# A second pair of PSUM banks for the scores of attention's first two heads, and an earlier place for ScalarE's function load

**Trace summary.** The page is one execution under the profiler, slowest core; times in us unless marked ns, Lnnn a source line. Parts: engine busy times, 40 slices in busy tenths (PEclk is TensorE's granted clock), DMA queues, the critical chain, the costliest instruction groups (busy, mean ns, idle before and its releaser), DMA issues.

```text
span 2325.9 us, 34021 instructions
## 1 busy us (share of the span) xinstructions
PE 2192.0 (94%) x11560; PEld 1798.5 (77%) x11560; DVE 1326.9 (57%) x1734; ACT 1067.0 (46%) x1597; POOL 995.1 (43%) x621
## 2 busy tenths in 40 slices
PE   6899879999988998899999999998799999999999
PEld 4777756666657888788788899997678888888887
DVE  6778756777747988323332267767464374374222
ACT  2444438888875877512222356665322122122111
POOL 0111138999997777100000387773153163153110
PEclk9999978999998988999999999999899999999999
DMA  5687753333335665535545567878565565465443
GB/s 182 216 253 236 235 173 83 97 104 97 98 85 192 235 216 194 176 109 190 175 128 161 185 258 285 306 294 301 169 205 181 161 216 167 162 212 169 156 136 99
DMA packets 208916, 424.60 MB, mean 183 GB/s; under 512 B 16482, under 2 KB 132194, under 8 KB 181940
## 3 DMA queue, kind: packets, MB, share of 16 engines
q1 hardware_dynamic: 208820, 423.31, 55.8%
HBM read 284.31 MB, written 138.67 MB: 182 GB/s over the span
## 4 chain that ended last, share of the span: by engine, by line
PE 71%; DVE 9%; DMA 8%; ACT 5%; issue 4%; POOL 1%; SPq 1%; DVEq 0%; ACTq 0%; POOLq 0%
PE s_psF L2674 8%; PE s_psF L2675 8%; PE s_psF L2676 8%; PE s_m_psG L2300 7%; PE s_m_psU L2300 7%; PE s_w_psA L1884 5%; PE s_w_psB L1884 5%; PE s_psO L901 4%; PE s_psS L849 4%; DMA s_q_xc<-xP 4%; PE s_psX L878 3%; DVE s_a_mx L928 2%; DMA s_f_q<-wq 2%; PE s_w_psR L1386 1%; PE s_w_psT L1916 1%
## 5 line engine op out<-in xcount | busy, mean ns | idle before, releaser
L2674 PE MATMUL s_psF<-s_f_wh,s_f_xh 128*128 128x512 f32 x1024 | 402.0, 393 | 10.2 <-DVE s_f_xl L2553 5.4
L2676 PE MATMUL s_psF<-s_f_wh,s_f_xl 128*128 128x512 f32 x1024 | 400.8, 391 | 0.0
L1033 POOL TENSOR_TENSOR s_a_pl<-s_a_pf,s_a_ph 128x1024 fp32r<-128x1024 f32 x128 | 302.1, 2396 | 20.8 <-ACT s_a_pf L990 20.7
L2549 ACT ACTIVATE s_f_xh<-s_f_xl 128x2048 fp32r<-128x2048 f32 x64 | 122.7, 1917 | 392.7 <-PE s_psF L2676 329.4
L2647 POOL TENSOR_TENSOR s_f_xb<-s_f_xb,s_f_fb 128x512 f32<-128x512 f32 x64 | 95.1, 1486 | 359.3 <-DMA s_f_xb<-x 340.7
L928 DVE TENSOR_REDUCE s_a_mx<-s_psS 128x1 f32<-128x512 f32 (+7 forms) x256 | 185.1, 754 | 107.6 <-PE s_psS L857 107.2
L2052 POOL TENSOR_TENSOR s_w_yl<-s_w_y,s_w_yh 128x1024 fp32r<-128x1024 f32 x32 | 76.1, 2401 | 372.0 <-ACT s_w_yh L1964 372.0
L2674 PEld LDWEIGHTS s_psF<-s_f_wh,s_f_xh 128*128 128x128 f32 x1024 | 194.0, 189 | 53.2 <-DVE s_f_xl L2553 7.3
L2676 PEld LDWEIGHTS s_psF<-s_f_wh,s_f_xl 128*128 128x128 f32 x1024 | 193.6, 189 | 40.6
L2553 DVE TENSOR_TENSOR s_f_xl<-s_f_xl,s_f_xh 128x2048 fp32r<-128x2048 f32 x64 | 161.9, 2530 | 81.5 <-ACT s_f_xh L2549 81.5
L2675 PE MATMUL s_psF<-s_f_wl,s_f_xh 128*128 128x512 f32 x512 | 201.8, 394 | 0.0
(11 more groups left out here) (310 smaller groups left out, 5666.1 us busy)
## 6 DMA issues: line engine op xcount, KB each, us to landing
s_f_xl<-xnT SPq DMA_DIRECT2D x64, 1024.0 KB, 5.6
s_q_xt<-xT SPq DMA_DIRECT2D x16, 1024.0 KB, 7.7
s_q_xc<-xP SPq DMA_DIRECT2D x16, 1024.0 KB, 9.6
hsD<-s_q_hs SPq DMA_DIRECT2D x16, 1024.0 KB, 4.9
s_w_hin<-hsD SPq DMA_DIRECT2D x16, 1024.0 KB, 5.0
hs<-s_w_res SPq DMA_DIRECT2D x16, 1024.0 KB, 3.9
s_m_raw<-giT SPq DMA_DIRECT2D x32, 512.0 KB, 4.4
mlpT<-s_m_mo SPq DMA_DIRECT2D x64, 256.0 KB, 2.4
```

Of the source, the lines that this page charges most:

```text
L1033: pool.tensor_tensor(pl[:, r, cols], pf[:, j - 1], ph[:, r, cols], ALU.subtract).then_inc(pl_ok, 1)
L2674: pe.matmul(out[:], xh[:, u % 2, kt], high(c, kt), start=(kt == 0), stop=False)
L2676: mm = pe.matmul(out[:], xl[u % 3][:, kt], high(c, kt), start=False, stop=(kt == KD - 1))
```

**Old kernel.**

- median of 3 runs: 2334.76 us (2333.36 to 2341.98)
- profiled execution: 2327.63 us, span 2325.9 us
- TensorE (PE) busy: 2192.0 us, 94%
- VectorE (DVE) busy: 1326.9 us, 57%
- ScalarE (ACT) busy: 1067.0 us, 46%
- GpSimd (POOL) busy: 995.1 us, 43%
- mean granted TensorE clock: 0.971
- attention: about 319 to 697 us of the span

**Reference program.**

```python
def attention(qkv_in, qkv_w, pos):               # b=2, l=1024, 16 heads of 32
    q, k, v = jnp.split(qkv_in, 3, axis=-1)
    ...                                          # projections
    q = rope(q, pos); k = rope(k, pos)
    scores = jnp.einsum('bqhd,bkhd->bhqk', q, k) / np.sqrt(HD)
    scores = jnp.where(jnp.tril(...), scores, -1e30)
    p = jax.nn.softmax(scores, axis=-1)
    return jnp.einsum('bhqk,bkhd->bqhd', p, v).reshape(b, l, H)
```

**Change tried.** In steps 0 and 1 the ten groups of scores alternate between `psS` and `psO`: group n (counted over both heads) waits for the maxima of group n-2. Group 1 waits for the readers of `psQ` first. The wait for all banks of the projections moves from the start of step 1 to the transposition of the maxima in step 1. From step 2 on the scores use `psS` alone, as before. Apart from that, the instruction that loads the set with exponential and logarithm moves from the start of the first write to the start of attention, behind the preparation of the weights.

```diff
+        def outputs_out(pe):
+            pe.wait_ge(rot_ab, 2 * TILES)
+            pe.wait_ge(v_ok, TILES)
+
         def banks_out(pe):
             pe.wait_ge(qt_lo, 2 * TILES)
             pe.wait_ge(rot_ab, 2 * TILES)
...
+        def bank_of(s, g):
+
+            other = s.reg is None and s.off < 2 and (SG * s.off + g) % 2
+            return psO[:].rearrange("p b n -> p (b n)") if other else psS
+
+        def maxima_until(n):
+
+            return QT * (n // SG) + reduced[n % SG]
...
                 if g == 0:
                     pe.wait_ge(in_[p], dma_count(s, RING, 6))
-                if due(s, QT, reduced[g - 1] if g else 0):
+                psS = bank_of(s, g)
+                if s.reg is None and s.off < 2:
+                    if SG * s.off + g == 1:
+                        qkv["outputs_out"](pe)
+                    if SG * s.off + g >= 2:
+                        pe.wait_ge(mx_ok, maxima_until(SG * s.off + g - 2))
+                else:
                     pe.wait_ge(mx_ok, count(s, QT, reduced[g - 1] if g else 0))
...
             def turn_max(s, slot):
+                if s.reg is None and s.off == 1:
+                    qkv["banks_out"](pe)
                 pe.wait_ge(mx_ok, count(s - 1, QT, QT))
...
             def body(s, slot, live):
-                if s.reg is None and s.off == 1:
-                    qkv["banks_out"](pe)
                 for i in range(SG):
...
         def maxima(dve, s, slot, g):
+            psS = bank_of(s, g)
             dve.wait_ge(s_mm, count(s, SG, g + 1))
...
         def scalar(act, after):
 
-            act.add_instruction(mybir.InstLoadActFuncSet(
-                name=nc.get_next_instruction_name(), engine=mybir.EngineType.Activation, act_func_set_id=EXP_LN_SET))
-
...
             qkv["scalar"](act)
             w1["prepare_scalar"](act)
+            act.add_instruction(mybir.InstLoadActFuncSet(
+                name=nc.get_next_instruction_name(), engine=mybir.EngineType.Activation, act_func_set_id=EXP_LN_SET))
             att["scalar"](act)
```

More of the change, by code:

```diff
@@ L731, in build_qkv @@
                     state_stored=state_stored, projected=projected, reads_out=reads_out, banks_out=banks_out,
-                    values_made=values_made, added=added)
+                    outputs_out=outputs_out, values_made=values_made, added=added)
 def build_attention(nc, io, k, zone, qkv):
```

**Estimate beforehand.** The first two heads were taken as bound by VectorE (15.8 us), with head 2's row loads capping the gain at 8.5 us. Adding 0.3 (function load) and 0.5 (clock) gave about 9.3 us: 2325.5 us, range 2319 to 2331.5.

**After the run.** Run time stayed within half a per cent, down by 0.44%.

| | before | after |
|---|---|---|
| median of 11 runs each | 2334.76 us | 2322.77 us |
| ratio, 95% interval | | 0.9956 (0.9936 to 0.9976) |
| profiled execution, span | 2325.9 us | 2317.6 us |
| first scores of attention to head 2's first scores | 24.7 us | 15.7 us |
| head 2's first scores to head 3's first scores (one head's period) | 13.2 us | 13.3 us |

The predicted time, 2325.5 us, lies 2.7 us above the measured one. The last three rows are differences of start times in the two traces. They are taken within each trace, because attention's first matmul stood at 319.3 us before and at 321.4 us after.

What follows compares the result with a forecast made beforehand.

Steps and rivals of the forecast that it cites:

- The gain of the stretch: First two heads, up to head 2's first scores: two pairs of banks overlap scores and reductions, gaining 8.5 us after the cap.
- capped by the loads of head 2's rows: Loads behind the last q and k stores land at about 335.5 instead of 338, capping the gain at 8.5 us.
- VectorE's own bound: First two heads: VectorE's work and remaining waits take about 15.8 instead of 24.7 us, a gain of 8.9.
- The function load: Load of 1.28 us leaves the first exponential's wait for an idle stretch: at most 0.5 us, 0.3 in the sum.
- The clock: Denser TensorE work may bring the clock up sooner in the heads: 0 to 2.5 us, 0.5 in the middle.
- The way to a slower kernel that had been named: Clock stays low for eight more heads, each 2.5 us longer: about 2346 us; slower was given 0.03.
- the gain is carried to the end: The sum of about 9.3 us, 0.4%, reaches the kernel's end, as all later stages wait in line.

**Why the prediction came out, and where its steps missed.**

The main cause of the result: in the first two heads nothing but scores and maxima is to be done, and with one pair of banks TensorE and VectorE took turns. With two pairs the scores of a group are made during the reduction of the group before. From attention's first scores to head 2's the time fell from 24.7 to 15.7 us, VectorE's wait for scores from 13.5 to 3.7 us, and all of attention from 376.9 to 368.0 us. With two pairs in head 0 alone the stretch took 21.2 us, so the gain goes with the groups that have the overlap.

- The gain of the stretch was put at 8.5 us, capped by the loads of head 2's rows. It was 9.0 us, and the loads were the cap: TensorE's wait for head 2's scores was ended by the DMA of head 2's keys, 1.5 us after VectorE's last maxima. The loads were issued 9.1 us after the first scores instead of 12.4, that is 3.3 us sooner, where 2.5 had been expected. The 2.5 came from ScalarE's halves of the last remainders, ready 6.0 us after the first scores before; in the trace after they were ready at 4.4 us, and the remainders followed VectorE's fourth reduction at 5.3 us, where they had started at 8.6.
- VectorE's own bound was mis-sized: 15.8 us foreseen, made up of 12.95 busy, 0.8 to the first maxima, 1 for handovers and 1 for scores at the lower clock outlasting a reduction. VectorE was done after 14.2 us (12.45 busy, 1.0 to the first maxima, 0.7 of waits for scores). No handover is seen where the next group is ready: reductions follow each other without a gap. So the two bounds were not as close as the 0.4 us foreseen but 1.5 us apart. With the rows of head 2 loaded earlier the DMA wait went away and VectorE's maxima ended the stretch, though after 15.2 us, as it waited 0.69 us for a late ScalarE on the way.
- The function load, given 0 to 0.5 us and 0.3 in the sum, was worth nothing. Head 2 takes 13.2 to 13.3 us with the load of 1.28 us ahead of its first exponential (three traces) and without it (five); moved alone it left the time at 0.9995 of before (0.9975 to 1.0015). TensorE sets the pace there, busy 12.4 of 13.2 us, and what ended its waits in head 2 before the change was VectorE's maxima (0.56 and 0.15 us), never ScalarE. "At most 0.5" was right, the term in the sum was not.
- The clock was to come back sooner within the heads, 0.5 us in the sum, and that was nought too. The granted clock fell to 0.50 at 6.6 us after the first scores (5.3 before) and came back 18 us after head 2's first scores in both traces, so head 2 took 13.2 and 13.3 us and head 3 took 12.5 us both times. The time at 0.50 is some 10 us shorter (mean 0.73 instead of 0.63 from 319 to 370 us), but 9 of these are the shorter stretch itself, and the later fall lies inside that stretch: no gain beside the 9.0 us. The way to a slower kernel that had been named, a clock that stays low for eight more heads, did not happen.
- The two terms that were too high by 0.8 us together (function load and clock) and the one that was too low by 0.5 nearly cancel by luck, so 9.3 us were foreseen and 9.0 came, 8.9 over all of attention. The overlap and its cap were right as a mechanism; the terms beside them were not. That the forecast time lies within 2.7 us of the first median is chance in part too, as another dozen runs of the same kernel had a median 9.7 us higher. That the gain is carried to the end holds in the profiled pair (8.3 us of span). In time it is less sure: 2322.77 against 2334.76 us (0.9956, 0.9936 to 0.9976), 12.0 us less, was followed by 2332.49 against 2334.67 (0.9991, 0.9975 to 1.0008), 2.2 us less, for the same kernel. Taken together, 47 runs with alternating banks, with the function load at either place, against 63 of the kernel before give 7.2 us (5.1 to 9.3). The 8.9 us of attention fit into that; whether one or two of them are given back in later stages stays open.

The Trainium skill, "ScalarE: Activation LUTs", section "What ACT_TABLE_LOAD costs", has about 1283 ns for the load, which the trace agrees with (1.28 us), and about 1380 ns of drain beside it. The traces show no such addition, here with ScalarE idle for 13.5 us ahead of the load: between the end of the matmul that the first exponential waits for and the exponential there are 1.38 us with the load and 0.10 us without, so it cost its 1.28 us and no more. The measurement decides.

**What to carry to other kernels.**

Look for the steps in which a software pipeline fills: buffers of a later step stand empty there, and two engines that take turns on one buffer show as two waits for each other of like size (13.5 and 11.0 us in a stretch of 24.7). Ahead of such a change, ask what else the next step waits for, and since when: the DMA of the next head's rows stood 1.5 us behind the new end. A function load moved out of a wait gains only if the engine that sets the pace stood waiting for it. At its new place it should not stand right ahead of a short instruction that such an engine waits for: with head 2's rows loaded earlier, VectorE, which then ended the stretch, waited 0.69 us for one. And a gain of 9 us in 2330 asks for more than a dozen runs of each kernel, with their clocks beside the times.

**What the runs showed of the hardware.**

The granted clock fell to 0.50 (1.2 GHz) during the first heads' scores: 3.3 to 5.3 us after the first of them with one pair of banks in use, or with two in head 0 alone (three traces), and 5.6 to 6.8 us with two pairs in both heads (five). From 318 to 324 us TensorE was busy for 2.9 of the 6 us before the change and for 3.7 after it. The clock stayed at 0.50 until 17.5 to 19.1 us after head 2's first scores in all eight traces, though TensorE was busy for 12.4 of the 13.2 us of head 2.

One and the same stretch of some 1480 matmuls, the first write, took 245.7 to 261.3 us in eight profiled executions, at mean granted clocks of 0.93 to 0.86. The change acts ahead of this stretch, and the two kernels without it took 246.0 and 249.1 us there. That spread of 15.6 us is nearly twice the gain that was to be measured. Over the 47 runs with alternating banks in both heads, a mean granted clock lower by 0.001 goes with a time longer by 1.9 us, and two comparisons of the whole change with a dozen runs each gave 0.9956 (mean clock 0.971) and 0.9991 (0.969).
